# Steps of a deformable sampling moved against the layers that run beside them, and three loads of index blocks issued later

### What does this kernel compute?

```python
x = x + _L0_conv_ref(_gn(x), ...)   # linear attention over chunks of 1024 positions
x = x + _L1_conv_ref(_gn(x), ...)   # 3x3 offsets conv, bilinear resampling per channel, 3x3 conv
x = x + _L2_conv_ref(_gn(x), ...)   # 3x3 conv, computed by FFT in the reference
x = x + _L3_conv_ref(_gn(x), ...)   # deformable conv:
    sim = _similarity(x)                                  # cosines with the 8 neighbours
    om = _conv3x3(concat([x, sim]), cm_weight, cm_bias)   # 54 -> offsets (2 x 9) and mask (9)
    val = g00*(1-wy1)*(1-wx1) + g01*(1-wy1)*wx1 + g10*wy1*(1-wx1) + g11*wy1*wx1   # 4 corners
    out = einsum('bckhw,ock->bohw', val * mask, weight) + bias
```

### Which lines change?

No arithmetic is changed. On SyncE, in the cosine stage the load of the next group's block comes at tiles 2 and 14, behind that tile's stores, where it came at tiles 0 and 12, ahead of them; at the end of a pair's preparation the load of the first block that is sampled in the next stage (`take_meta(OWN_GROUPS, 0)`) comes behind the store of `OWN`'s output, the load of `res` and the store of the fourth part of the indices and weights. On ScalarE and TensorE the steps stand in other places in the twelve tiles of layer 1's resampling. VectorE loses the parameter `at_once`, which had always its default, so its instructions are those of before.

```diff
                 for t in range(RT):
+                    put_tile(t, t % 2)
                     g = G_COSINES + t // 12
-                    if sample and t % 12 == 0:
+                    if sample and t % 12 == 2:
                         sp.wait_ge(weighted, g * STEPS + CREDIT)
                         load_meta(g + 1, (g + 1) % 2)
-                    put_tile(t, t % 2)
...
-                sp.wait_ge(weighted, (OWN + 1) * STEPS + CREDIT)
-                take_meta(OWN_GROUPS, 0)
                 store_out(OWN)
                 load_res(OWN + 1)
                 store_meta(PARTS - 2)
+                sp.wait_ge(weighted, (OWN + 1) * STEPS + CREDIT)
+                take_meta(OWN_GROUPS, 0)
                 store_out(OWN + 1)
...
-                    if s % at_once == 0:
-                        first = STEPS * KK + s * 4 * KK
...
-                    w = ps[:, 4, s % at_once * 4 * KK:(s % at_once + 1) * 4 * KK]
+                    if s == 0:
...
+                    w = ps[:, 4, s * 4 * KK:(s + 1) * 4 * KK]
...
-                steps_of(G_NORM, (1,))
+                steps_of(G_NORM, (1, 2))
...
-                        if h == 1:
-                            steps_of(t + G_TAPS, (0,))
-                        else:
-                            steps_of(t + (G_TAPS - 1), (2,))
-
...
                             steps_of(t + (G_TAPS - 1), (3,))
                         else:
                             steps_of(t + G_TAPS, (1,))
+                        steps_of(t + G_TAPS, (2 * h,))
                     ch.restart()
-                steps_of(G_TAPS + DTILES - 1, (2, 3))
+                steps_of(G_TAPS + DTILES - 1, (3,))
...
-                        steps_of(t + G_TAPS, (2 * h,))
                         for i in range(2):
                             if following is not None:
                                 offset_bank(*following, 2 * h + i)
-                        steps_of(t + G_TAPS, (2 * h + 1,))
+                            steps_of(t + G_TAPS, (2 * h + i,))
 
                 for b in range(4):
                     offset_bank(0, 0, b)
-                    steps_of(G_NORM, ((), (2,), (), (3,))[b])
+                    steps_of(G_NORM, ((), (2,), (3,), ())[b])
```

More of the change, by code:

```diff
@@ L790, in gathered_up_to, with weigh @@
                     return p * (GROUPS * group) + (g * group + ((OWN_GROUPS - GROUPS) * group + one * (s // NG + 1)))
-                def weigh(g, slot, s, sum_on_pe, at_once):
+                def weigh(g, slot, s, sum_on_pe):
                     b = s % NG
@@ L799, in weigh @@
                     Gq = G[:, b].rearrange("p k (q c) -> p q k c", c=C)
-                    if s % at_once == 0:
-                        first = STEPS * KK + s * 4 * KK
-                        of_group = metas[:, slot, first:first + at_once * 4 * KK] if isinstance(slot, int) else \
-                            metas[:].rearrange("p e m -> p (e m)")[:, bass.ds(slot * META + first, at_once * 4 * KK)]
-                        ch.own(ch.after().tensor_copy(ps[:, 4, 0:at_once * 4 * KK], of_group))
-                    w = ps[:, 4, s % at_once * 4 * KK:(s % at_once + 1) * 4 * KK]
+                    if s == 0:
+                        of_group = metas[:, slot, STEPS * KK:] if isinstance(slot, int) else \
+                            metas[:].rearrange("p e m -> p (e m)")[:, bass.ds(slot * META + STEPS * KK, STEPS * 4 * KK)]
+                        ch.own(ch.after().tensor_copy(ps[:, 4, 0:STEPS * 4 * KK], of_group))
+                    w = ps[:, 4, s * 4 * KK:(s + 1) * 4 * KK]
                     if sum_on_pe:
@@ L837, in finish, with steps_of @@
                               group_added, g + 2)
-                def steps_of(g, slot, steps, sum_on_pe=True, first=False, at_once=STEPS):
+                def steps_of(g, slot, steps, sum_on_pe=True, first=False):
                     if sample or (isinstance(g, int) and g >= OWN):
                         for s in steps:
-                            weigh(g, slot, s, sum_on_pe, at_once)
+                            weigh(g, slot, s, sum_on_pe)
                             if s == 1 and not first:
```

### What does the profiler show before the change?

One profiled execution on the slowest core, in us unless ns is written; L12 is line 12 of the kernel. 1 busy time (PEld: TensorE's weight loads), 2 busy tenths in 40 slices (PEclk: granted clock), 3 DMA queues, 4 the chain that ended last, 5 costly groups with the idle time before them and its releaser, 6 DMA issues. The chain is left out here.

```text
span 8103.9 us, 86580 instructions
## 1 busy us (share of the span) xinstructions
PE 5089.5 (63%) x27042; PEld 3332.1 (41%) x27042; DVE 5224.4 (64%) x5533; ACT 2716.1 (34%) x5192; POOL 5367.1 (66%) x5204
## 2 busy tenths in 40 slices
PE   5676877777767667687767767687767742222222
PEld 4343335555544335555544345455544321111111
DVE  6698567588763676687854676687754664444444
ACT  2487322256522312265512312265602410000000
POOL 0000047778777777787777777787777777777776
PEclk8888888888888889898888889888888875555555
DMA  2000143333343643333343643433343643333333
GB/s 84 23 0 24 43 142 115 111 118 93 93 128 113 185 150 109 110 117 93 93 132 111 185 147 112 130 91 93 93 134 112 188 128 112 113 112 113 112 113 104
DMA packets 444574, 887.65 MB, mean 110 GB/s; under 512 B 119136, under 2 KB 269976, under 8 KB 441294
## 3 DMA queue, kind: packets, MB, share of 16 engines
q0 software_dynamic: 248832, 679.81, 28.3%
q1 hardware_dynamic: 192078, 129.65, 5.6%
q10 hardware_dynamic: 3456, 75.50, 2.4%
HBM read 761.93 MB, written 121.53 MB: 109 GB/s over the span
## 5 line engine op out<-in xcount | busy, mean ns | idle before, releaser
L715 POOL DMA_INDIRECT gathered_corners<-gather_table,metas x5184 | 5360.1, 1034 | 2718.0 <-issue 1560.1
L1498 PE MATMUL ps<-ident,weighted_corners 128*128 128x128 f32 (+1 forms) x7680 | 1226.4, 331 | 1042.4 <-DVE weighted_corners L809 978.9
L1498 PEld LDWEIGHTS ps<-ident,weighted_corners 128*128 128x128 f32 (+1 forms) x7680 | 1110.8, 168 | 1212.3 <-issue 797.3
L809 DVE TENSOR_TENSOR weighted_corners<-gathered_corners,ps 128x2304 f32<-128x2304 f32 x384 | 980.7, 2554 | 665.7 <-DMA gathered_corners<-gather_table,metas 582.0
L1243 ACT COPY sampled_by_channel<-ps 128x512 f32<-128x512 f32 x576 | 335.6, 583 | 3088.6 <-PE ps L1501 1562.4
L1578 PE MATMUL ps<-region,woff 128*128 (+2 forms) x3456 | 1184.1, 501 | 68.8 <-ACT ps L1358 45.6
L1501 PE MATMUL ps<-ident,weighted_corners 128*128 128x128 f32 (+1 forms) x960 | 228.9, 396 | 1315.4 <-DVE weighted_corners L828 1171.2
L1578 PEld LDWEIGHTS ps<-region,woff 128*128 128x128 f32 x3456 | 673.7, 198 | 544.4 <-issue 89.2
L1501 PEld LDWEIGHTS ps<-ident,weighted_corners 128*128 128x128 f32 (+1 forms) x960 | 152.2, 192 | 1386.3 <-issue 1255.6
L1485 PE MATMUL ps<-sampled_by_channel,w 128*64 128x256 f32 x2880 | 621.9, 423 | 6.7 <-ACT sampled_by_channel L1244 6.6
L822 DVE TENSOR_TENSOR ps<-gathered_corners,ps 128x1152 f32<-128x1152 f32 x136 | 185.3, 1362 | 595.4 <-DMA gathered_corners<-gather_table,metas 594.0
(11 more groups left out here) (233 smaller groups left out, 7450.8 us busy)
## 6 DMA issues: line engine op xcount, KB each, us to landing
gathered_corners<-gather_table,metas POOLq DMA_INDIRECT x5184
x_after_layer<-region ACTq DMA_DIRECT2D x8, 4608.0 KB, 14.7
gather_table<-work SPq DMA_DIRECT2D x192, 192.0 KB
region<-in_x_dram ACTq DMA_DIRECT2D x12, 1536.0 KB, 7.8
region<-x_after_layer ACTq DMA_DIRECT2D x4, 4608.0 KB, 15.7
res<-x_after_layer SPq DMA_DIRECT2D x144, 128.0 KB
out_dram<-ob SPq DMA_DIRECT2D x144, 128.0 KB
metas<-indices_and_weights SPq DMA_DIRECT2D x132, 90.0 KB
```

The source lines that it names most:

```text
L715: pool.indirect_dma_start(out=G[:, s % NG, k, :], out_offset=None, in_=table, in_offset=bass.IndirectOffsetOnAxis(ap=idx[:, s * KK + k:s * ...
L809: ins = ch.after().tensor_tensor(W[:].rearrange("p q (k c) -> p q k c", c=C), Gq, w4, ALU.mult)
L1498: mm = pe.matmul(out_m, W[:, q, 128 * m:min(128 * m + 128, KK * C)], ident[:, :], start=q == 0, stop=q == 3, is_transpose=True)
```

### What were the times without the change?

| | before |
|---|---|
| median of 3 runs | 8106.95 us |
| profiled execution: its own time, span | 8105.64 us, 8103.9 us |
| GpSimd (POOL) busy | 5367.1 us, 66% |
| VectorE (DVE) busy | 5224.4 us, 64% |
| TensorE (PE) busy | 5089.5 us, 63% |
| ScalarE (ACT) busy | 2716.1 us |
| gathers (L715 POOL) | 5184, 5360.1 us busy, 1034 ns each |
| mean granted TensorE clock | 0.802 |

### Did it help?

Run time went up by 1.4%.

The changed kernel took 8219.3 us (median of 4 runs, 8216.9 to 8225.1) beside 8107.4 us of the kernel before: a ratio of 1.0139, interval 1.0121 to 1.0156, slower by 112 us. The profiled execution spans 8215.5 us where the one before spans 8103.9 us. The forecast was 8134 us.

A forecast was written before the change was run, and what follows sets the result against it. The prediction took GpSimd, issuing gathers one behind the other, to bound everything touched from about 1097 us. Stalls of 14 + 9 + 9 + 5 = 37 us, less 7 and 3 us, gave +27 us: 8134 us, range 8110 to 8158.

The forecast's parts named there:

- GpSimd bounds the whole run from 1097 us on: Sampling tiles: GpSimd never rests there, so new places of turns on TensorE and ScalarE win at most 7.8 us.
- The load at the end of a preparation comes late and GpSimd stalls for it: End of each pair's preparation: metas load behind the L665 store stalls GpSimd 14, 9, 9 and 5 us, 37 in sum.
- gave back 10 us: Taken off the stalls: 7 us for L809 waits a late GpSimd no longer has, 3 us for gathers missing VectorE's slowing.
- The cosine stage's load still comes tens of us early: Cosine stage: the index block's load, two tiles later, still comes tens of us early; no us added to the sum.
- Late gathers miss VectorE's slowing: GpSimd's gathers after the late loads: they now miss VectorE's slowing, which takes 3 us off the loss.

### Why the prediction missed

**The main cause.** The kernel became 112 us slower, and 85 us of it come from the new places of the sampling steps in the resampling tiles of layer 1. With them moved on TensorE and ScalarE and the loads left alone, the kernel took 1.0100 times its time (1.0083 to 1.0117). They cost this only together: ScalarE's move alone measured 1.0001 (0.9991 to 1.0011), TensorE's 0.9992 (0.9982 to 1.0001). ScalarE's copy of a step at the end of its half tile must wait for TensorE's turn. TensorE now computes an offset bank (matmuls of the next tile's offsets) ahead of that turn, and in both halves the bank waits for ScalarE: for the end of its half in one, and in the other also for the copy that ends the previous group, ahead of the projection. So the two engines take turns: some 16.1 us of ScalarE without a gap in each half, then 12.0 us in one and 13.7 us in the other until the turn is done, 57.9 us in the tile followed here and 56.4 us in the mean, where the gathers had set a pace of 54.8 us. VectorE then waits for ScalarE's activations that prepare its next operand (`default_steps`), weighs late, and GpSimd, which had waited 7.8 us for that weighing in the whole run, waits 126.4 us. VectorE's waits in the resampling of the third pair show what changed hands. Before (3500 to 4100 us):

```profile
DVE weighted_corners L809 <- DMA gathered_corners<-gather_table,metas: 46.3, 26, 2.8
DVE ps L804 <- DMA gathered_corners<-gather_table,metas: 23.5, 8, 3.0
```

After (3540 to 4190 us; L808 is L809 of before), where none for gathers is left:

```profile
DVE work L982 <- ACT work L1322: 79.9, 23, 4.1
DVE weighted_corners L808 <- PE ps L1493: 41.3, 14, 9.4
```

**GpSimd bounds the whole run from 1097 us on, so other engines' order can't matter: wrong, and the step that failed.** It read a bound of the kernel before as one of the kernel after. It was true that GpSimd hardly waited. From that the forecast took that the new places could win at most 7.8 us, and it gave no term for a loss. What the runs showed in its place: the new places made a chain of TensorE and ScalarE longer than the gathers' pace, at 85 us. The trace of before had the margin in it: in the resampling of the third pair VectorE waited 46.3 us (L809) and 23.5 us (L804) for gathers, 70 us over twelve tiles, under 6 us a tile. A chain that is lengthened by more than its margin takes the lead from GpSimd. The parts of this one stood in the timeline of before as well: ScalarE's instructions of a half take some 16 us, a bank 6 us, a turn 2.3 us and 4.5 us behind idle time. Adding up the shortest of them, 49 us a tile, doesn't show the danger; by the estimate below it takes TensorE's slower matmuls behind the waits too.

**The load at the end of a preparation comes late and GpSimd stalls for it, 37 us in sum: right in place, and close in size.** The stalls forecast were 14, 9, 9 and 5 us; in the changed kernel they were 10.7, 8.9, 8.7 and 4.5 us, 33 us in sum, and with that load moved alone 12.1, 8.8, 8.8 and 4.7 us. The first was sized too large since the 72 gathers ahead of it took 95.6 us and not some 93. The forecast gave back 10 us and expected +27 us; the load alone measured +24 us (1.0030, 1.0018 to 1.0041). That the 10 us came out is in part luck: 7 us of them were to come off the waits for the weighing in the prepared layers, and these fell by 3 us (7.8 to 4.9), while those in the offset stage rose by 8 us (58.1 to 66.4). This load was the smaller part of the result.

**The cosine stage's load still comes tens of us early: wrong, at no cost.** It was counted as two tiles later. But its old place ahead of the first tile lay in the stage before: SyncE had issued it at 2690.95 us in the second pair, and the stage's first stores come 29 us after that. Behind the third tile's stores it went out at 2777.55 us, and GpSimd stood 9.65 us. With that load moved alone GpSimd stalled 28 us for such blocks and the kernel measured 0.9998 (0.9988 to 1.0007), since in the offset stage behind it GpSimd has to wait for VectorE in any case: the waits there fell from 58.1 to 32.0 us. The same stall is free ahead of a stretch that VectorE bounds, and is lost ahead of one that GpSimd bounds.

**Late gathers miss VectorE's slowing, 3 us for the late loads: not shown for the loads, though the effect is there for the steps.** With the load at the end of a preparation moved alone GpSimd was busy 7 us less in its gathers, with both loads moved 3 us more, so no sign stands. In the changed kernel GpSimd idles 142 us more and its gathers take 30 us less, and with the steps moved alone 32 us less. The same gather takes 0.95 us alone (at 3671.32 us in the changed kernel) and 2.04 us beside VectorE's COPY_PREDICATED (at 3706.64 us), and of the 30 us some 19 are those of gathers that overlap one. The Trainium skill, GPSIMD Engine Reference, section Key points, says that GpSimd shares its SBUF interfaces with VectorE and contends with its instructions that have two SBUF inputs; the trace agrees, with these two durations. With the steps moved alone GpSimd waited 131 us more for the weighing and only 85 us reached the end; the 32 us that its gathers took less are most of the difference.

**What stays open.** In one half of each tile the bank ahead of the turn took 7.1 to 8.7 us and not the 6.0 us that the next one takes, with TensorE idle 8.25 us just ahead of it in the tile followed. In the other half the second part of the projection took 4.53 us where the first took 2.37, behind 6.55 us of idle time. An estimate from these rows: with both at their short durations that tile would take 57.9 - 2.7 - 2.2 = 53.0 us, less than the gathers' 54.8 us. So the closed order alone may not have been enough to cost anything, without the slower matmuls that its waits brought; no run shows the loop with TensorE at full clock. The slow bank alone isn't enough either: with TensorE's order alone moved it took up to 8.65 us as well, at no cost. The moves outside the twelve tiles (one step's place once a preparation, on ScalarE and on TensorE) went along in these runs and were not separated; the 55 us more of the resampling lie within the tiles. How much of the loss goes by ScalarE's late default steps and how much by the second way, the weighing that waits 3.1 us a tile for the turn of the step ahead of it, was not separated either; with TensorE's order alone VectorE's waits for turns were 75 us in the run, beside 54 us before and 197 us in the changed kernel, and cost nothing.

### What carries over to other kernels?

An engine that never waits shows what bounds the kernel before, not how much slack the others have: before steps are moved, read how long the next engine waits for it in the stretch itself (here under 6 us a tile), follow every chain that leads back to its own start, and take the durations of instructions behind idle time along with the short ones. When two engines hand work to each other, look at both programs together: here a wait put at the end of one and work put ahead of its answer in the other were each free, and together they closed a loop. In this kernel a load of small index blocks belongs ahead of the bulk stores of its queue where GpSimd sets the pace behind it, and its real issue time is to be read from the queue's timeline, not from the tile that it stands beside.

### What did the runs show of the hardware?

TensorE's clock in the loop, from the windows of the changed kernel (us from:to, length, busy us of PE, PEld, DVE, ACT and POOL, granted clock, DMA share, GB/s): half a projection after 6.55 us without matmuls, a bank right behind it, and the bank that follows 8.25 us of idling.

```profile
3712.90:3717.40 4.50, 4.50 (x11) 2.17 (x11) 4.40 (x4) 0.00 (x0) 3.31 (x4) 0.50 0.29 86
3718.00:3723.00 5.00, 5.00 (x17) 2.96 (x16) 4.24 (x5) 0.00 (x0) 3.94 (x4) 1.00 0.31 92
3685.20:3693.60 8.40, 8.40 (x19) 4.67 (x19) 8.15 (x6) 0.00 (x0) 4.81 (x5) 0.69 0.21 62
```

The granted clock is 0.50, that is 1.2 GHz, over the ten matmuls of the half projection, which take 4.53 us; the ten just ahead of the idle time took 2.37 us. It is 1.00 (2.4 GHz) in the bank after them, and 0.69 on average in the bank behind the longer gap. So a wait that a new order brings can be paid for twice, as idle time and as slower matmuls behind it. But the resampling as a whole had the same clock, 0.85, before and after (third pair, first to last half tile, before and then after):

```profile
3485.40:4086.60 601.20, 462.33 (x1986) 322.84 (x1986) 497.15 (x342) 376.54 (x669) 481.16 (x395) 0.85 0.32 93
3533.90:4189.90 656.00, 479.98 (x2004) 307.20 (x2004) 500.87 (x345) 374.54 (x669) 498.07 (x419) 0.85 0.30 90
```

What changed is which matmuls stand behind idle time. In the whole run all offset banks took 1259.8 us where they had taken 1184.1, and the projections 724.7 us for 621.9, but the turns of the prepared layers 1081.4 us for 1226.4: before, many a turn stood behind TensorE's wait for the weighing and took 4.5 us where one behind a bank takes 2.3, as two rows of that timeline show:

```profile
3714.37 4.53 PE L1498 MATMUL ps<-ident,weighted_corners 128*128 128x128 f32 x20 [8.19 <-DVE weighted_corners L809]
...
3730.43 2.34 PE L1498 MATMUL ps<-ident,weighted_corners 128*128 128x128 f32 x20
```

In the changed kernel the slow matmuls stand between two of ScalarE's copies, on the path that sets the time of a tile. The Trainium skill, TensorE: Matmul & The Clock Gate, section Part 1: The HAM clock gate, says that the throttled state is the default and that activity releases it; the first three windows agree.
